# Value products in halves between the score products, and the first batch's loads moved into the prepare stage

## What was changed

In the cores of a0, a1 and b1 the value products of a step are split by columns: columns 0 to 255 of each head stand behind the first pair of scores (part 0), columns 256 to 511 behind the second (part 2). This holds for steps that have one value step whose columns begin below 256. The weights that spread the row blocks over the parts go from 2, 2, 4 to 4, 0, 4. In all four blocks the loads of units 0 and 1 are issued in prepare behind the stores of its block n = 3, those of units 2 and 3 behind block n = 5; prepare no longer waits for its last stores, which the core awaits before it loads unit 4. SyncE's loops are written out, and b0's stand-in entries go.

```diff
+EARLY = {3: (0, 1), 5: (2, 3)}
+FIRST_UNITS = sum(EARLY.values(), ())
...
-    parts = [(s, part, (BW - q0) * cost) for s, (_, _, q0, _) in enumerate(steps) for part, cost in enumerate((2, 2, 4))]
+    parts = [(s, part, (BW - q0) * cost) for s, (_, _, q0, _) in enumerate(steps) for part, cost in enumerate((4, 0, 4))]
...
+def load_unit(sp, A, scratch, u, loaded):
+    q = u % RING_Q
+    for h in range(2):
+        for first, count in ((0, 3), (3, 2), (5, 1)):
+            r0 = HALF * h + D * first
+            sp.dma_start(A["K"][q][r0:r0 + D * count, :, :],
+                         scratch["k"][u, h, 0:count, :, :, :].rearrange("c d r n -> (c d) r n")).then_inc(loaded[q], 16)
+        for t in range(NTERM):
+            r0 = HALF * h + D * t
+            sp.dma_start(A["Q"][q][r0:r0 + D, :, :], scratch["q"][u, h, Q_TERMS[t], :, :, :]).then_inc(loaded[q], 16)
...
+                if n in EARLY:
+                    for half in range(2):
+                        sp.wait_ge(stored[half], store_done)
...
+                    for u in EARLY[n]:
+                        (load_latent_unit if latent else load_unit)(sp, A, scratch, u, loaded)
...
-            load(0)
-            load(1)
             move_maxima(0)
+            for half in range(2):
+                sp.wait_ge(stored[half], 16 * 6 * (NB // 2))
...
+                lo, hi = q0 if first else BW // 2, BW if second else BW // 2
                 for j in range(HG):
-                    mm = pe.matmul(acc[VW * j:VW * (j + 1), q0:BW], A["V"][u % 2][:, kt, j, :],
-                                   prob[:, s % RING_P, j, q0:BW], start=kt == 0, stop=last)
-                mm.then_inc(pv_done, 1)
+                    mm = pe.matmul(acc[VW * j:VW * (j + 1), lo:hi], A["V"][u % 2][:, kt, j, :],
+                                   prob[:, s % RING_P, j, lo:hi], start=kt == 0, stop=last and second)
+                if second:
+                    mm.then_inc(pv_done, 1)
...
+            def in_halves(s):
+                return len(values[s]) == 1 and steps[values[s][0] % NS][2] < BW // 2
...
                             if part == 0 and len(values[s]) > 1:
                                 value_at(u, values[s][0], general)
+                            elif part == 0 and in_halves(s):
+                                value_at(u, values[s][0], general, second=False)
                         elif values[s]:
-                            value_at(u, values[s][-1], general)
+                            value_at(u, values[s][-1], general, first=not in_halves(s))
```

More of the change, by code:

```diff
@@ L159, in beside_of, with load_latent_unit @@
     return beside, early, parts[split_at][0]
+def load_unit(sp, A, scratch, u, loaded):
[8 more added lines that the diff above has]
+            sp.dma_start(A["Q"][q][r0:r0 + D, :, :], scratch["q"][u, h, Q_TERMS[t], :, :, :]).then_inc(loaded[q], 16)
+def load_latent_unit(sp, A, scratch, u, loaded):
+    q = u % RING_Q
+    for t in range(NTERM):
+        for name, dst, piece in (("ql", A["Q"], Q_TERMS[t]), ("kl", A["K"], K_TERMS[t])):
+            sp.dma_start(dst[q][D * t:D * (t + 1), :, :],
+                         scratch[name][u, :, piece, :].rearrange("(j d) n -> d j n", d=D)).then_inc(loaded[q], 16)
+        r0 = R_ROW + 4 * t
+        sp.dma_start(A["Q"][q][r0:r0 + 4, :, :],
+                     scratch["qr"][u, :, Q_TERMS[t], :].rearrange("(j d) n -> d j n", d=4)).then_inc(loaded[q], 16)
+        one = scratch["kr"][u // G, :, K_TERMS[t], :]
+        sp.dma_start(A["K"][q][r0:r0 + 4, :, :], one.unsqueeze(1).broadcast_to([4, HG, S])).then_inc(loaded[q], 16)
 def over_blocks(eng, first, ahead, rest_of):
@@ L226, in attention_prepare @@
         turned = {n: sb("turned" + n, [r, BW]) for n, r in parts if n in roped}
-        pieces = {n: sb("pieces" + n, [r, 2, 3, BW], BF16) for n, r in parts}
+        pieces = A["pieces"]
         if suffix:
@@ L243, in attention_prepare @@
         third_ready = {n: sem("third_" + n) for n, _ in parts}
-        stored = [sem("stored0"), sem("stored1")]
+        stored, loaded = A["stored"], A["loaded"]
         dve_chain, pads_ready, zeros_ready = sem("dve_chain"), sem("pads_ready"), sem("zeros_ready")
@@ L264, in _ @@
                 sp.dma_start(dst, src).then_inc(w_ready, 16)
-            for p in range(2):
-                sp.sem_inc(stored[p], store_done)
             if not latent:
@@ L272, in _ @@
                         sp.dma_start(A["K"][b][at:at + MAX_ROWS, :, :], ones[:, :, :]).then_inc(ones_stored, 16)
[L273 to L286, removed]
@@ L287, in _ @@
-            for p in range(2):
-                sp.wait_ge(stored[p], store_done * (NB // 2 + 1))
+            for n in range(NB):
+                i, p = n // 2, n % 2
+                if not latent:
+                    for name in "qk":
+                        sp.wait_ge(third_ready[name], n + 2)
+                        for c in range(3):
+                            sp.dma_start(
+                                scratch[name][i * G:(i + 1) * G, :, c, :, :, p * BW:(p + 1) * BW].rearrange("u h d r n -> (u h) (d r) n"),
+                                pieces[name][:, p, c, :]).then_inc(stored[p], 16)
+                for dst, name, first, rows, entries in stores:
+                    sp.wait_ge(third_ready[name], n + 2)
+                    sp.dma_start(
+                        scratch[dst][i * entries:(i + 1) * entries, :, :, p * BW:(p + 1) * BW].rearrange("u r c n -> (u r) c n"),
+                        pieces[name][first:first + rows, p]).then_inc(stored[p], 16)
+                if n in EARLY:
+                    for half in range(2):
+                        sp.wait_ge(stored[half], store_done)
+                    if latent:
+                        sp.wait_ge(pads_ready, 2)
+                        sp.wait_ge(zeros_ready, RING_Q)
+                    for u in EARLY[n]:
+                        (load_latent_unit if latent else load_unit)(sp, A, scratch, u, loaded)
@@ L389, in split @@
                     if name == order[0]:
-                        act.wait_ge(stored[p], store_done * (i + 1))
+                        act.wait_ge(stored[p], store_done * i)
                     if has_bias:
@@ L654, in attention_core @@
             low_ready, low_stored, floors_loaded = sem("low_ready"), sem("low_stored"), sem("floors_loaded")
-        loaded = [sem(f"loaded{b}") for b in range(RING_Q)]
+        loaded, stored = A["loaded"], A["stored"]
         v_loaded = sem("v_loaded")
@@ L690, in _ @@
         def _(sp):
[L691 to L700, removed]
             def move_maxima(v):
@@ L708, in move_maxima @@
                         sp.dma_start(A["Q"][v % RING_Q][to:to + 1, :, :], mT[at:at + HG // 2 * KT, v % 2, :]).then_inc(m_loaded[v % 2], 16)
-            load(0)
-            load(1)
             move_maxima(0)
+            for half in range(2):
+                sp.wait_ge(stored[half], 16 * 6 * (NB // 2))
             def body(u, general):
[L715 to L719, removed]
+                if u + 2 < UNITS and u + 2 not in FIRST_UNITS:
+                    sp.wait_ge(pv_done, NS * (u - 1))
+                    load_unit(sp, A, scratch, u + 2, loaded)
                 if floor and general:
@@ L830, in output_of, with through_v @@
                 mm.then_inc(st_full, 1)
-            def through_v(u, s, general):
+            def through_v(u, s, general, first=True, second=True):
                 qb, kt, q0, diagonal = steps[s]
@@ L845, in through_v, with value_at @@
                 last = s + 1 == NS or steps[s + 1][0] != qb
+                lo, hi = q0 if first else BW // 2, BW if second else BW // 2
                 for j in range(HG):
-                    mm = pe.matmul(acc[VW * j:VW * (j + 1), q0:BW], A["V"][u % 2][:, kt, j, :],
-                                   prob[:, s % RING_P, j, q0:BW], start=kt == 0, stop=last)
-                mm.then_inc(pv_done, 1)
-            def value_at(u, t, general):
+                    mm = pe.matmul(acc[VW * j:VW * (j + 1), lo:hi], A["V"][u % 2][:, kt, j, :],
+                                   prob[:, s % RING_P, j, lo:hi], start=kt == 0, stop=last and second)
+                if second:
+                    mm.then_inc(pv_done, 1)
+            def value_at(u, t, general, first=True, second=True):
                 if t >= 0:
-                    through_v(u, t, general)
+                    through_v(u, t, general, first, second)
                 elif u > 0:
-                    through_v(u - 1, NS + t, general)
+                    through_v(u - 1, NS + t, general, first, second)
+            def in_halves(s):
+                return len(values[s]) == 1 and steps[values[s][0] % NS][2] < BW // 2
             for kind, b in before:
@@ L1036, in latent_core @@
         acc_copied, acc_turned = sem("acc_copied"), sem("acc_turned")
-        stand_in, stand_in_prob = sem("stand_in"), sem("stand_in_prob")
+        stand_in_prob = sem("stand_in_prob")
         NLOAD = 4 * NTERM
@@ L1047, in _ @@
```

(12 more changed lines are left out.)

## What the kernel has to compute

```python
def attention(x):                       # B, S, E = 4, 1024, 128; H = 16, d = 8
    q, k, v = split(layernorm(x) @ W1 + b1)
    w = einsum('bhqd,bhkd->bhqk', q, k) * scale
    a = softmax(causal(w))              # block b1 has no causal mask
    return einsum('bhqk,bhkd->bhqd', a, v) @ Wp
# x += a0(x); x += f0(x); x += b0(x); x += f0(x)
# x += a1(x); x += f1(x); x += b1(x); x += f1(x)
```

## Baseline

| | |
|---|---|
| time, median of 3 | 4502.54 us (4492.24 to 4507.74) |
| profiled execution, its own time | 4479.87 us |
| its span | 4478.1 us |
| PE busy | 3603.7 us (80%) |
| DVE busy | 2702.5 us (60%) |
| ACT busy | 2840.4 us (63%) |
| POOL busy | 1524.0 us (34%) |
| mean DMA traffic | 25 GB/s |

### One profiled run, no edit

The page is one execution under the profiler, slowest core; times in us unless marked ns, Lnnn a source line. Parts: engine busy times, 40 slices in busy tenths (PEclk is TensorE's granted clock), DMA queues, the critical chain, the costliest instruction groups (busy, mean ns, idle before and its releaser), DMA issues. The chain is left out here.

```text
span 4478.1 us, 68559 instructions
## 1 busy us (share of the span) xinstructions
PE 3603.7 (80%) x22280; PEld 1824.0 (41%) x22426; DVE 2702.5 (60%) x4383; ACT 2840.4 (63%) x5382; POOL 1524.0 (34%) x1662
## 2 busy tenths in 40 slices
PE   3888877965998797588885399994788888739998
PEld 2233335741222575233321377772122222237776
DVE  5776646444666644667764744446888888474444
ACT  3566655754887475266663278872577777628887
POOL 0121214742222275222221078881000000008887
PEclk8799987987999699799997599997799999959999
DMA  3010100014322000211000100002000000010000
GB/s 97 23 30 23 30 1 20 0 31 92 64 50 43 20 0 18 57 30 29 25 23 1 43 1 1 0 7 78 15 21 18 16 22 16 1 43 1 1 0 19
DMA packets 81822, 113.42 MB, mean 25 GB/s; under 512 B 25830, under 2 KB 59532, under 8 KB 80244
## 3 DMA queue, kind: packets, MB, share of 16 engines
q1 hardware_dynamic: 81144, 109.67, 9.3%
q0 software_dynamic: 384, 0.08, 0.0%
HBM read 79.26 MB, written 29.94 MB: 24 GB/s over the span
## 5 line engine op out<-in xcount | busy, mean ns | idle before, releaser
L1852 POOL TENSOR_TENSOR f_low<-f_hs,f_high 128x512 fp32r<-128x512 f32 x832 | 1073.7, 1293 | 503.3 <-ACT f_high L1803 466.8
L1838 DVE TENSOR_TENSOR f_hs<-f_h,f_psS 128x512 f32<-128x512 f32 x832 | 572.1, 688 | 713.2 <-ACT f_h L1809 708.3
L974 DVE TENSOR_REDUCE a_halfmax<-a_row 128x2 f32<-128x1024 f32 (+3 forms) x768 | 705.3, 955 | 307.0 <-PE a_row L813 154.2
L935 ACT ACTIVATE a_prob<-a_st 128x512 f32<-128x512 f32 (+3 forms) x1536 | 645.6, 497 | 265.3 <-PE a_st L873 264.4
L1809 ACT ACTIVATE f_h<-f_psH,f_b 128x512 f32<-128x512 f32 x832 | 572.6, 688 | 268.2 <-PE f_psH L80 268.1
L974 DVE TENSOR_REDUCE b_halfmax<-b_row 128x2 f32<-128x1024 f32 x512 | 601.4, 1220 | 133.3 <-PE b_row L803 133.3
L935 ACT ACTIVATE b_prob<-b_st 128x512 f32<-128x512 f32 x1024 | 533.0, 606 | 139.5 <-PE b_st L873 138.2
L1803 ACT ACTIVATE f_high<-f_hs 128x512 fp32r<-128x512 f32 x832 | 518.0, 623 | 1.5 <-DVE f_hs L1838 0.9
L873 PE MATMUL a_st<-a_Q,a_K 51*128 51x512 bf16 (+3 forms) x1536 | 359.5, 339 | 122.9 <-ACT a_prob L935 113.7
L78 PE MATMUL f_psY<-f_high,f_W2h 128*128 128x512 f32 x832 | 403.9, 485 | 2.6 <-POOL f_low L1852 2.6
L773 POOL TENSOR_SCALAR_AFFINE_SELECT a_prob<-a_prob 128x512 f32<-128x512 f32 x256 | 162.6, 635 | 608.6 <-ACT a_prob L935 608.6
(11 more groups left out here) (350 smaller groups left out, 4792.2 us busy)
## 6 DMA issues: line engine op xcount, KB each, us to landing
a_Q<-scratch_q SPq DMA_DIRECT2D x384, 32.0 KB
f_stage<-in_f_W SPq DMA_DIRECT2D x4, 2304.0 KB
b_Q<-scratch_ql SPq DMA_DIRECT2D x108, 64.0 KB
b_K<-scratch_kl SPq DMA_DIRECT2D x108, 64.0 KB
scratch_q<-a_piecesq SPq DMA_DIRECT2D x48, 128.0 KB
scratch_k<-a_piecesk SPq DMA_DIRECT2D x48, 128.0 KB
a_K<-scratch_k SPq DMA_DIRECT2D x64, 96.0 KB
b_Q<-scratch_q SPq DMA_DIRECT2D x192, 32.0 KB
```

The costliest lines, as they stand in the source:

```text
L935: nc.scalar.activation(prob[:, s % RING_P, j, q0:BW], st[n % ST][:, q0:BW], ACT.Exp, scale=scale).then_inc(st_read, 1)
L974: nc.vector.tensor_reduce(halfmax[:, v % 2, pr::HG // 2, qt, half], row[n % RS][:, :, 0:width], AX_X, ALU.max).then_inc(row_read, 1)
L1838: nc.vector.tensor_tensor(hs[:, k % RA, :], h[:, k % RA, :], psG[(NE * p + e) % 2][:, :], ALU.mult).then_inc(hs_ready, 1)
L1852: nc.gpsimd.tensor_tensor(low[:, k % RH, :], hs[:, k % RA, :], high[:, k % RH, :].bitcast(F32), ALU.subtract).then_inc(low_ready, 1)
```

## A guess before measuring

In b1's core no engine was taken as full: a loop through two set the pace, then VectorE would. 50 us from b1 plus 40 from a0 and a1 minus 20 for loads made 70 us won: 4433 us, range 4380 to 4490.

## Measured

The kernel now needs 2.6% less time.

The changed kernel takes 4383.41 us (median, 4378.75 to 4393.39), the kernel before in the same comparison 4504.85 us: a ratio of 0.9739, 95% interval 0.9713 to 0.9764, or 121 us less. The two profiled executions differ by less, 4478.1 and 4382.8 us of span: the one of before was 25 us faster than its own median, the one of after at its median. So the traces place 95 us of the 121.

The account below looks back on a forecast made before the run.

Parts of the forecast that it names:

- b1's loop: b1's core: a loop through two engines, neither full, sets the 2.66 us step; the change shrinks it by about 0.4 us.
- VectorE then bounds it: b1's core: VectorE's 2.36 us limits the shortened step, winning 0.25 to 0.3 us on about 12 of 16 steps, 50 us.
- a0 and a1: about 20 us each from their split steps: Cores of a0 and a1: only four of twelve steps split, row blocks merely dealt out anew; about 20 us won each.
- only the second half stays in the loop: b1's core: half the value products fill TensorE's wait; the halves cost about 1.28 us instead of 1.07, the loop shrinks 0.4.
- The loads: 20 us lost: Prepare: 72 early loads, 24 us on SyncE, delay the last stores; a0 loses about 9 us, the four layers 20 together.

## Review

### Why the prediction was right in direction and in b1's loop, and too low

The main cause of the 121 us is the splitting of the value products. The kernel before with that edit alone took 4389.5 us instead of 4504.2, a ratio of 0.9737 (0.9718 to 0.9756), and by the traces 70.9 us of its gain lie in the core of b1 (702.8 us instead of 773.7). The measured 4383 us lie at the lower end of the predicted range of 4380 to 4490; 70 us of gain had been forecast.

**b1: a step loses up to 0.3 us because VectorE then bounds it, 50 us in all. Size missed.** The loop through TensorE and ScalarE was read rightly. The prediction had the loop shrink by about 0.4 us, and the step fell from 2.66 to 2.24. What failed is the bound put on it: "VectorE's 2.36 us then bounds the step". The 2.36 us were the length of two reductions that ran one behind the other and then stopped. In the trace after, seven in a row take 8.01 us and one that stands alone 1.23: (8.01 - 1.23) / 6 = 1.13 us for each that another follows, 2.26 us for a step's two. A row of busy time has the tail of its last instruction in it, which a following one covers. The Trainium skill has this in Perfetto Trace Analysis, Optimizing Scalar/DVE Operations: part of the profiled latency of an operation, its write acknowledgement, overlaps with the next instruction. The trace agrees: besides the reductions, twelve exponentials in a row take 6.62 us, 0.55 each, where their mean length is 0.60. With 12 split steps in a unit 0.42 us make 5.0 us; the unit fell from 45.1 to 40.6 us between like points, 4.5 us, and 16 units give the 72 us of the traces. Part of the missing half microsecond is a wait that hardly stood in the way before: a unit's first scores now wait for the transfer of the row maxima, from 3160 to 3760 us 14 times and 9.6 us in all, before once and 0.4 us. Which of the engines bounds the step now stays open: TensorE's products (2.24 us), VectorE (2.26) and ScalarE (2.2) lie within 0.1 us.

**a0 and a1: about 20 us each from their split steps, the rows "merely re-dealt". Size right, in part by luck.** The traces gave 23.4 and 18.2 us. At like granted clock (0.94 or 0.95) a unit took 32.3 us in a0 and 32.7 in a1 before, 30.7 and 31.3 with the halves alone, 31.8 in both with the new row weights alone, and 30.7 and 30.8 with both edits. So the halves bring most of it, but the rows are not merely re-dealt: alone they take 0.5 and 0.9 us off a unit. Over 16 units the 1.6 and 1.9 us of both edits would make 26 and 30 us, an estimate. Less came of it because before, 5 of 15 units in a0 and 9 of 15 in a1 ran at full clock, and with the whole change none. In a1 of the kernel before a unit took 31.1 us at full clock and 32.7 at 0.95. The forecast had no term for the clock.

**Why halves, and not just another place.** The prediction had it that value products move into TensorE's wait and only the second half stays in the loop. With the value products moved whole to the earlier place, a step of b1 took 2.61 us and the core 779.9: nothing won (at full clock its units gained 0.9 us, where the halves gain 4.4). Row, pair, row, pair, values is the same cycle wherever it is begun. What fits both outcomes is the longest stretch between two pairs of scores, which the three score banks must bridge for ScalarE (no run changed this stretch by itself): from the start of the value block to the next scores it was about 1.2 us (value block 1.0, row pair 0.2), and with halves it is about 0.8.

**The loads: 20 us lost. Right in sign and cause, large in size.** The early loads alone made the kernel 13.6 us slower (4517.7 against 4504.2), and the traces show 12.5 us in prepare; the whole change lies 16.9 us above the kernel with the cores' part alone (4366.5 us). In a0 TensorE's wait of 21.50 us for loads went, as forecast, and one of 15.15 us at the barrier came in its place: SyncE's 72 issues pushed the last store from 84.7 to 102.3 us and stopped ScalarE for 13.02 us in front of a full buffer; the core started at 103.6 us, forecast 106. (84.7 and 24 us of loads make 108.7; the forecast put the last store near 104 without a term for the difference.) With half of the early loads the time was 4354.2 us, 29 below the whole change. The Trainium skill says in Trainium Kernel Development and Optimization, Key Constraints, that DMAs issued by SP, ACT and POOL run on the same 16 DMA engines, and that issuing from several only saves the sequencer's issue time. Issue time is what ran short in a0, where SyncE issued from 60.5 to 102.3 us with no pause above 0.5 us; no run here issued the loads from another engine.

The forecast of 70 us was thus low by b1's 22 us, by 7 us of loads and by some 20 us that the timed runs show beyond the traces. These 20 go with the granted clock: the profiled execution of before ran at 0.899, and among 20 timed executions of that kernel the time falls from 4512.6 us at 0.891 to 4490.2 at 0.897; a straight line through them gives 4485 us at 0.899, an estimate, where the profiled one took 4479.9. In which stages the timed runs lose them can't be seen, as they have no trace.

### What to carry to other kernels

In a loop that repeats, moving a block whole to another place in program order may only rename the cycle; dividing it changes the cycle. The ceiling that an engine sets is to be taken from a run of its instructions without gaps, not from the busy length of short runs. And loads brought forward on a queue that also carries stores are paid for by the stores behind them: count the issues between a buffer's store and the engine that waits for the buffer. And before two edits are ranked by the length of a stage, look at the granted clock of each, and compare stretches where it is alike.

### What the runs showed of the hardware

Value products of half the width cost TensorE more than half: from the start of a 512-wide group of eight to the next product 1.00 us, of a 256-wide one 0.57, so a pair costs 0.14 us more, and it was worth it.

The granted clock moved the same order of work. In the kernel with the early loads alone a1's core took 554.2 us and in the kernel before 543.2, with the same products in the same order. This is the row of the former for 405 us of that core (engines' busy time, then PEclk, DMA share, GB/s):

```profile
1955.00:2360.00 405.00, 346.80 (x3266) 123.48 (x3261) 274.66 (x320) 265.99 (x667) 82.72 (x173) 0.93 0.09 25
```

The mean granted clock here is 0.93 of the upper level, 2.4 GHz; in the kernel before, from 1940 to 2340 us, it was 0.97. A unit of a1's core in the kernel before took 31.1 us at full clock and 32.7 where the mean was 0.95. In the middle stretches of a0's and a1's cores all four kernels with halves had 0.93 to 0.95, and those without 0.96 to 1.00 but for this one. Whether the halves bring the lower clock isn't shown.
